# Step 4 ahead of the second dispatch table's turning, plain steps in one bank, and a last projection by partition halves

**Profile.** The page is one execution under the profiler, slowest core; times in us unless marked ns, Lnnn a source line. Parts: engine busy times, 40 slices in busy tenths (PEclk is TensorE's granted clock), DMA queues, the critical chain, the costliest instruction groups (busy, mean ns, idle before and its releaser), DMA issues.

```text
span 82.1 us, 1289 instructions; the slowest of 8 cores (80.3 to 82.1 us)
## 1 busy us (share of the span) xinstructions
PE 69.3 (85%) x378; PEld 33.2 (40%) x378; DVE 45.1 (55%) x176; ACT 31.9 (39%) x80; POOL 32.8 (40%) x58
## 2 busy tenths in 40 slices
PE   0019999978499999999499999999988999999950
PEld 0004666867376333363134244243323244344240
DVE  4688644532986979359705708537254318357320
ACT  6006432334031335654527426246261237037030
POOL 6156000202140260042899263059999996000000
PEclk9999999999999999999999999999999999999999
DMA  0510399760000000169611597999900000010002
GB/s 25 102 27 14 92 213 179 144 154 12 0 0 0 0 0 16 73 143 243 185 24 64 192 32 160 271 239 229 217 12 0 0 0 8 0 57 7 0 0 64
DMA packets 8359, 6.56 MB, mean 80 GB/s; under 512 B 3488, under 2 KB 6304, under 8 KB 8352
## 3 DMA queue, kind: packets, MB, share of 16 engines
q1 hardware_dynamic: 8192, 6.41, 36.2%
q10 hardware_dynamic: 160, 0.07, 0.3%
HBM read 6.14 MB, written 0.33 MB: 79 GB/s over the span
## 4 chain that ended last, share of the span: by engine, by line
PE 72%; POOL 8%; DVE 6%; DMA 4%; issue 4%; ACT 3%; SPq 0%; DVEq 0%; ACTq 0%; POOLq 0%
PE bank L811 18%; PE bank L846 12%; PE bank L819 11%; PE bank L693 8%; PE bank L816 4%; DMA xs<-in_x 4%; PE bank L833 4%; POOL y_buf L346 3%; POOL xd L341 3%; PE bank L797 2%; PE bank L720 2%; PE bank L708 2%; POOL y_buf L352 1%; PE bank L699 1%; PE bank L860 1%
## 5 line engine op out<-in xcount | busy, mean ns | idle before, releaser
L652 DVE TENSOR_TENSOR g_buf<-s_buf,bank 128x512 f32<-128x512 f32 x32 | 22.0, 688 | 20.5 <-ACT s_buf L445 19.2
L811 PE MATMUL bank<-xst,w_in 64*128 64x512 f32 x64 | 32.5, 642 | 0.0
L445 ACT ACTIVATE s_buf<-bank 128x512 f32<-128x512 f32 x32 | 19.1, 598 | 22.4 <-PE bank L811 22.4
L819 PE MATMUL bank<-xd,w_in 64*128 64x512 f32 x52 | 23.6, 606 | 0.5 <-POOL xd L341 0.5
L341 POOL TENSOR_TENSOR xd<-xst,disp 128x512 f32<-128x512 f32 x13 | 16.3, 1274 | 8.1 <-DMA disp<-dispatch 8.1
L811 PEld LDWEIGHTS bank<-xst,w_in 64*128 64x128 f32 x64 | 11.9, 199 | 11.4 <-issue 11.3
L846 PE MATMUL bank<-g_buf,w 128*64 128x512 f32 x52 | 12.5, 604 | 0.0
L819 PEld LDWEIGHTS bank<-xd,w_in 64*128 64x128 f32 x52 | 8.7, 186 | 5.0 <-issue 3.3
L816 PE MATMUL bank<-xst,w_in 64*128 64x512 f32 x12 | 8.2, 808 | 0.0
L708 PE MATMUL bank<-ident,xn 128*128 128x128 f32 x4 | 1.8, 463 | 5.9 <-DVE xn L549 5.9
L846 PEld LDWEIGHTS bank<-g_buf,w 128*64 128x64 f32 x52 | 3.2, 136 | 8.6 <-DVE g_buf L652 5.0
(11 more groups left out here) (111 smaller groups left out, 80.8 us busy)
## 6 DMA issues: line engine op xcount, KB each, us to landing
disp<-dispatch SPq DMA_DIRECT2D x14, 128.0 KB, 3.8
w_in<-in_L_ffn_w SPq DMA_DIRECT2D x4, 256.0 KB, 7.7
disp<-dispatch SPq DMA_DIRECT2D x2, 512.0 KB, 11.6
disp<-dispatch SPq DMA_DIRECT2D x2, 384.0 KB, 7.8
w<-in_L_ffn_w SPq DMA_DIRECT2D x1, 512.0 KB, 7.1
disp<-dispatch SPq DMA_DIRECT2D x2, 256.0 KB, 8.9
xs<-in_x SPq DMA_DIRECT2D x2, 128.0 KB, 2.8
out<-o_buf SPq DMA_DIRECT2D x1, 128.0 KB, 1.7
```

Of the source, the lines that this page charges most:

```text
L445: nc.scalar.activation(s_buf[:, done % S_BUFS, :], ps_h1[done % TRIPLE][:, :], ACT.Silu).then_inc(silu_done, 1)
L652: nc.vector.tensor_tensor(g_buf[:, n % G_BUFS, e, :], s_buf[:, done % S_BUFS, :], ps_h2[done % TRIPLE][:, :], ALU.mult).then_inc(hidden_ma ...
L811: nc.tensor.matmul(ps_h1[done % TRIPLE][:, :], w_in[halves[1 - e], k, e, :], xst[halves[1 - e], q, :], start=True, stop=True).then_inc(h1_ ...
L819: nc.tensor.matmul(ps_h2[done % TRIPLE][:, :], w_in[own, k, e, :], xd[own, (scaled(n) - 1) % XD_BUFS, :], start=True, stop=True).then_inc( ...
```

**Old kernel.**

| what | value |
|---|---|
| time, median of 3 runs | 83.46 us (83.14 to 83.88) |
| the profiled execution's own time | 83.87 us |
| its span, slowest core (all cores) | 82.1 us (80.3 to 82.1) |
| TensorE matmul busy | 69.3 us (85%) |
| VectorE, ScalarE, GpSimd busy | 45.1 us, 31.9 us, 32.8 us |
| share of the chain that ended last | PE 72%, POOL 8%, DVE 6%, DMA 4%, issue 4%, ACT 3% |
| granted TensorE clock | 1.0 of full speed in every slice |
| last projections, in the chain | 75.32 to 78.07 us, then ScalarE's copy from 78.09 |
| last VectorE addition | 79.67 to 79.96 us |

**Reference program.**

```python
logits = einsum('bsd,de->bse', x, gate_w) + gate_b        # x: layer-normed tokens, d = 64, 16 experts
probs = softmax(logits); top_probs, top_idx = top_k(probs, 2)
top_probs = top_probs / sum(top_probs)
dispatch = sum(one_hot(top_idx, 16) * top_probs[..., None], axis=-2)
h1 = einsum('bsd,edh->bseh', x, w1)
h2 = einsum('bsd,edh->bseh', x, w2)
hidden = silu(h1) * h2                                    # h = 128
expert_out = einsum('bseh,eho->bseo', hidden, w3)
t = t + einsum('bseo,bse->bso', expert_out, dispatch)
```

**Change tried.** Five things. TensorE expands step 4 before it turns the second table, with GpSimd's and ScalarE's orders to match. The three plain projections all use bank 6, each after the one before has been copied out. SyncE reads all parts of the first table, the plain steps' part last, before any of the second. GpSimd scales step 11 ahead of weighing the third plain step. The last step's two projections signal apart; ScalarE copies the upper 64 partitions and VectorE the lower 64, in two column halves, and the turning back is done for the upper and then for the lower partitions, accumulated in the same banks.

```diff
--- before.py
+++ after.py
@@ -191,7 +191,9 @@
         disp_in = [sems(f"disp_in{q}_", len(DISPATCH_PARTS[q])) for q in range(PAIRS)]
         h1_made, h2_made, silu_done, hidden_made, xd_made = sem("h1_made"), sem("h2_made"), sem("silu_done"), sem("hidden_made"), sem("xd_made")
         y_made, y_kept, weighed, summed = sem("y_made"), sem("y_kept"), sem("weighed"), sem("summed")
-        projected, acc_kept, acc_left, acc_right, acc_T, last_left, last_right = sem("projected"), sem("acc_kept"), sem("acc_left"), sem("acc_right"), sem("acc_T"), sem("last_left"), sem("last_right")
+        projected, projected_upper, projected_lower, acc_kept, acc_upper, upper_turned, acc_left, acc_right, acc_T, last_left, last_right = (
+            sem("projected"), sem("projected_upper"), sem("projected_lower"), sem("acc_kept"), sem("acc_upper"), sem("upper_turned"), sem("acc_left"), sem("acc_right"),
+            sem("acc_T"), sem("last_left"), sem("last_right"))
         o_half, o_made, o_left, o_right = sem("o_half"), sem("o_made"), sem("o_left"), sem("o_right")
         o_out = sems("o_out", PAIRS + 1)
 
@@ -233,8 +235,7 @@
 
         dispatch_psum = bank[7][0:E * J, 0:P]
 
-        def plain_psum(n):
-            return bank[6 + n // 2]
+        plain_psum = bank[6]
 
         acc_psum = [bank[6], bank[7]]
         ps_r = bank[6]
@@ -272,10 +273,8 @@
                     for two in range(2):
                         sp.dma_start(disp[halves[two], q, own, :], dispatch_v[two, q, own, :].partition_broadcast(HALF)).then_inc(disp_in[q][i], 16)
 
-            read_table(0, range(EP - PLAIN))
-            read_table(1, (0, 1))
-            read_table(0, (EP - PLAIN,))
-            read_table(1, (2, 3))
+            for q in range(PAIRS):
+                read_table(q, range(len(DISPATCH_PARTS[q])))
             sp.wait_ge(o_made, 1)
             sp.dma_start(out_v[:, 0, :], o_buf[:, 0, :]).then_inc(o_out[0], 16)
             sp.wait_ge(o_left, 1)
@@ -356,8 +355,9 @@
             weights(0)
             token_inverse(1, 0)
             scale(3)
+            scale(4)
             weights(1)
-            for n in range(4, EP):
+            for n in range(5, EP):
                 scale(n)
             scale(8)
             scale(9)
@@ -365,8 +365,8 @@
             weigh(1)
             scale(10)
             add(1)
+            scale(11)
             weigh(2)
-            scale(11)
             add(2)
             scale(12)
 
@@ -434,7 +434,7 @@
 
             def keep_plain(n):
                 act.wait_ge(y_made, n + 1)
-                nc.scalar.activation(y_buf[:, n, :], plain_psum(n)[:, :], ACT.Copy).then_inc(y_kept, 1)
+                nc.scalar.activation(y_buf[:, n, :], plain_psum[:, :], ACT.Copy).then_inc(y_kept, 1)
 
             def silu(n):
                 for e in range(2):
@@ -458,18 +458,17 @@
             keep_plain(1)
             share(1)
             silu(3)
+            silu(4)
             keep_dispatch(1)
             keep_plain(2)
-            silu(4)
             silu(5)
             for n in range(6, STEPS):
                 silu(n)
                 if n == 9:
                     act.wait_ge(projected, scaled(EP - 1))
                     nc.scalar.activation(acc[:, 0, :], acc_psum[0][:, :], ACT.Copy).then_inc(acc_kept, 1)
-            act.wait_ge(projected, scaled(STEPS - 1))
-            for own, kept in zip(columns, (acc_left, acc_right)):
-                nc.scalar.activation(acc[:, 1, own], acc_psum[1][:, own], ACT.Copy).then_inc(kept, 1)
+            act.wait_ge(projected_upper, 1)
+            nc.scalar.activation(acc[halves[0], 1, :], acc_psum[1][halves[0], :], ACT.Copy).then_inc(acc_upper, 1)
 
         @block.vector
         def _(dve):
@@ -681,6 +680,9 @@
                 if n == 13:
                     finish_first(0)
                     finish_first(1)
+            dve.wait_ge(projected_lower, 1)
+            for own, kept in zip(columns, (acc_left, acc_right)):
+                nc.vector.tensor_copy(acc[halves[1], 1, own], acc_psum[1][halves[1], own]).then_inc(kept, 1)
             for i, (turned, done) in enumerate(((last_left, o_left), (last_right, o_right))):
                 own = slice(i * J // 2 * C, (i + 1) * J // 2 * C)
                 dve.wait_ge(turned, 1)
@@ -824,26 +826,23 @@
 
                 if n == 0:
                     pe.wait_ge(logits_kept, 1)
-                elif n < PLAIN - 1:
+                else:
                     pe.wait_ge(y_kept, n)
-                else:
-                    pe.wait_ge(logits_kept, 2)
-                    pe.wait_ge(dT_kept, PAIRS)
                 for e in range(2):
-                    last = nc.tensor.matmul(plain_psum(n)[halves[e], :], w3[:, 2 * n + e, :], g_buf[:, n % G_BUFS, e, :], start=True, stop=True)
+                    last = nc.tensor.matmul(plain_psum[halves[e], :], w3[:, 2 * n + e, :], g_buf[:, n % G_BUFS, e, :], start=True, stop=True)
                 last.then_inc(y_made, 1)
 
             def project(n):
                 q, k = divmod(n, EP)
                 pe.wait_ge(hidden_made, 2 * n + 2)
+
                 if n == PLAIN:
-                    pe.wait_ge(y_kept, PLAIN - 1)
+                    pe.wait_ge(y_kept, PLAIN)
                 if n == EP:
-                    pe.wait_ge(y_kept, PLAIN)
                     pe.wait_ge(dT_kept, PAIRS)
                 begin = n in (PLAIN, EP)
                 for e in range(2):
-                    last = nc.tensor.matmul(acc_psum[q][halves[e], :], w3[:, 2 * k + e, :], g_buf[:, n % G_BUFS, e, :], start=begin, stop=(k == EP - 1))
+                    last = nc.tensor.matmul(acc_psum[q][halves[e], :], w3[:, 2 * k + e, :], g_buf[:, n % G_BUFS, e, :], start=begin, stop=(n == EP - 1))
                 last.then_inc(projected, 1)
 
             def untranspose():
@@ -852,13 +851,20 @@
                     last = nc.tensor.transpose(ps_r[:, j * P:(j + 1) * P], acc[:, 0, j * P:(j + 1) * P], ident[:])
                 last.then_inc(acc_T, 1)
 
-            def untranspose_last(i):
-
-                pe.wait_ge((acc_left, acc_right)[i], 1)
+            def project_last(half):
+
+                n = STEPS - 1
+                pe.wait_ge(hidden_made, 2 * n + half + 1)
+                nc.tensor.matmul(acc_psum[1][halves[half], :], w3[:, 2 * (EP - 1) + half, :], g_buf[:, n % G_BUFS, half, :],
+                                 start=False, stop=True).then_inc((projected_upper, projected_lower)[half], 1)
+
+            def untranspose_last(half, i):
+
                 for j in range(J // 2):
                     at = i * TOK // 2 + j * P
-                    last = nc.tensor.matmul(ps_last[i][:, j * C:(j + 1) * C], acc[:, 1, at:at + P], eye[:], start=True, stop=True)
-                last.then_inc((last_left, last_right)[i], 1)
+                    last = nc.tensor.matmul(ps_last[i][:, j * C:(j + 1) * C], acc[halves[half], 1, at:at + P], eye[halves[half], :],
+                                            start=(half == 0 and j == 0), stop=(half == 1 and j == J // 2 - 1))
+                return last
 
             pe.wait_ge(ident_ready, 1)
             pe.wait_ge(eyes_made, 5)
@@ -879,9 +885,9 @@
             logits(1)
             project_plain(1)
             expand(3)
+            expand(4)
             transpose_dispatch(1)
             project_plain(2)
-            expand(4)
             expand(5)
             project(3)
             project(4)
@@ -892,9 +898,19 @@
                 project(n)
                 if n == 12:
                     untranspose()
-            project(STEPS - 1)
-            untranspose_last(0)
-            untranspose_last(1)
+            project_last(0)
+            project_last(1)
+
+            pe.wait_ge(hidden_made, 2 * STEPS)
+            pe.wait_ge(acc_upper, 1)
+            for i in range(2):
+                untranspose_last(0, i).then_inc(upper_turned, 1)
+
+            pe.wait_ge(upper_turned, 2)
+            pe.wait_ge(acc_left, 1)
+            untranspose_last(1, 0).then_inc(last_left, 1)
+            pe.wait_ge(acc_right, 1)
+            untranspose_last(1, 1).then_inc(last_right, 1)
 
 
 _INS = ['x', 'L0_conv_w1', 'L0_conv_b1', 'L0_conv_w2', 'L0_conv_b2', 'L0_ffn_gate_w', 'L0_ffn_gate_b',
```

**Estimate beforehand.** TensorE was taken to set the pace, its queue full except for three holes. The terms -0.95 - 1.58 + 0.8 = -1.7 us took 83.46 to about 81.8 us, range 80.9 to 83.0.

**Outcome.** Change in run time: +2.5%.

The changed kernel took 85.65 us (median, 85.39 to 85.96) against 83.67 us for the kernel before in the same comparison: a ratio of 1.0246, with a 95% interval of 1.0178 to 1.0314. It is 2 us slower where 1.7 us faster had been forecast.

The account below looks back on a forecast made before the run.

Parts of the forecast that it names:

- the tail: Turning of the last sum by partition halves, 16 matmul instructions instead of 8, ends at 80.5 against 79.65: 0.8 us lost.
- The first hole: TensorE's 1.07 us of waits after step 3's expansion, to be filled by step 4's expansion: 0.95 us gained.
- The second hole: GpSimd's 4.27 us wait for the plain steps' part; reading it early starts weighing near 52 us: 1.58 us gained.
- the forecast's chain: First and second holes on the way to the last block: 0.95 us and 1.58 us gained.
- The forecast's rival: Plain part's traffic and later turning delay the second table, steps 8 to 11 wait 2.5 us: 84.1 us; slower 0.05.

**Why the forecast was wrong.**

**Main cause.** The kernel became 2 us slower through two losses that were run apart. With the new tail put alone into the kernel before, it took 85.42 against 83.96 us (ratio 1.0135, 1.1 us by the ratio). With all of the change but the tail it took 85.41 us (ratio 1.0150, 1.3 us). In the tail, the doubled turning (the last sum turned back to tokens by TensorE, once for each partition half) is the cost: with the split projection and copies kept and the turning made single again, the time was 84.12 us, ratio 0.9994. In the rest, the second dispatch table comes late: on the slowest core its write took 5.78 us instead of 1.80, because the reads moved ahead of it held the DMA engines, and the waits for it pay back more than was gained earlier.

**The first hole: right.** The forecast was that step 4's expansion fills the wait for the second table's weights and gains 0.95 us. The first accumulating projections begin 0.95 us earlier (mean of the eight cores 44.38 against 45.33 us). The forecast gave no working for 0.95 of the 1.07 us of waits, so the exact match is in part luck. And the date that counts later on comes from GpSimd.

**The second hole: this step failed.** The forecast was that reading the plain steps' part of the first table early would let the weighing begin near 52 us, since the part's 768 KB would move while the DMA queues idle, and that this gains 1.58 us. The wait for that part did vanish. What was missed is that ScalarE's 32 KB write of the second table has to pass at that moment. Before, it took 1.80 to 1.82 us; in the changed kernel it took 2.95 to 5.78 us. With only the order of reads changed and the write issued as early as before it took 5.52 to 6.48 us; with the order of reads restored and the write issued later, 1.80 to 1.95 us. So the reads in flight are its cause. The packets show how: on the slowest core of the changed kernel the 16 DMA engines were 99.5% busy with SyncE's reads for the first 2.5 us after the write's issue, and no packet of the write moved in them. The Trainium skill, DMA: Bandwidth & Descriptors, section "Issuing engines are not separate DMA queues", says that DMAs started from different engines run on the same 16 DMA engines and interleave. The trace agrees: from 44.6 to 46.0 us 75 packets of the write moved between 65 of the reads. The write's last five packets came later still, up to 47.05 us, with the reads' packets over by 45.64, and the landing was reported 0.8 us after them, where it was 0.35 us before.

The second table's first part then let GpSimd go on at 51.78 us on the slowest core, instead of 46.70 on the slowest core before. GpSimd scales steps 8 and 9 from this table before it weighs, so the weighing began at 52.03 to 54.83 us, on average 0.5 us earlier than before, but on the slowest core 0.6 us later. From the weighing to the last block of projections it is 21.0 us before and at least 20.6 us after, on every core: GpSimd starts one operation every 1.23 us there, and TensorE waits for the scaled tokens. The forecast wanted one distance between pairs of projections cut from 7.08 to 5.50 us and the others kept at 5.50. On the slowest core three of them became 6.99, 6.31 and 6.26 us: TensorE waited for GpSimd's scaling of steps 8 and 9, then of 11 and 13, so the slack of about 1 us that the forecast left to the scaling of steps 10 to 13 was not there. The early start is lost in these waits. The last block began 0.3 us later on the slowest core (75.53 against 75.25), though 0.9 us earlier on the median core. Where the second table came in time the forecast's chain held: on the one core that weighed at 52.03 us the last block began at 72.62, and 75.25 - 0.95 - 1.58 is 72.72. Three more cores weighed at 52.19 to 52.31 us but waited again, for the second table's third part, and began the last block at 73.24 to 74.19. And the time of a program on eight cores is the slowest core's.

By the ratio all but the tail costs 1.3 us (0.8 to 1.8), more than this one profiled execution shows. Each part of it costs alone, too. The order of reads alone gave a ratio of 1.0115 (1.0038 to 1.0191), and all but the tail and that order 1.0109 (1.0039 to 1.0178). The order of reads carries a second price, seen when the plain part was held until the write had landed: the write was quick (1.80 to 2.20 us), yet the second table's first part came 9.1 us after the first read was issued, and the time was 85.86 us. Whether the plain part comes ahead of the second table or behind its first two parts, something that GpSimd needs is late. The forecast's rival had named the second table's delay, as an unlikely way to 84.1 us. It should have been the main case: a slower kernel had a chance of 0.05, and the rival's 84.1 us is still under the 85.65 measured.

**The tail: right in kind, too small.** The forecast had 0.8 us lost: the turning of the upper half begins about 0.2 us earlier than the single one did (78.3 against 78.53), as its copy starts 0.4 us earlier, and the two turnings take 2.2 us. By the trace 1.41 us is lost on seven cores and 1.59 on the eighth. The two turnings took what was forecast, 2.23 us. The early start was the wrong term, since counted from the start of the last block the turning began 0.28 us later (3.56 against 3.28 us): the two projections into the two partition halves run side by side and end together, so ScalarE's copy of the upper half began at 78.35 and VectorE's of the lower at 78.40. Eight more matmul instructions added 1.13 us (2.23 against 1.10). The copies by halves added little: with them but a single turning the stretch from the last block to the last addition is 4.90 us instead of 4.71. The Trainium skill, TensorE: Matmul & The Clock Gate, section "LDWEIGHTS (loading the stationary operand)", says that the load takes its time by columns and not by the rows used. The trace agrees: eight loads of 64x128 took 0.96 us in the changed kernel, and eight of 128x128 took 0.97 us before. Halving the partitions halved nothing.

**What stays open.** Why the write's first packet waited 2.5 us on the slowest core, where on the other cores of the same execution it came 1.06 to 2.2 us after the issue, why its last five packets came about 1 us after the rest, and why its landing was then reported later than before, is not shown. The single bank for the plain steps and the new order of scaling were not run apart from the early expansion of step 4. Nor is it shown why the second table's parts came as late as they did when the plain part was read behind the write: for at least 1.9 us nothing moved, then only 100 GB/s. And the cores of one execution differ by up to 3 us in when they weigh, which no run here explains.

**What to carry to other kernels.**

An idle stretch of the DMA queues is not free if a small write that others wait for has to pass through it: look for the smallest transfer in the chain before a large one is moved ahead of it. Work gained on the busiest engine counts only if the engine that sets the next date (here GpSimd, 20.6 us or more from its weighing to the last block, on every core) moves too; find that constant distance first. Splitting a matmul by contraction rows into two passes doubles its instructions and their weight loads: 1.10 us became 2.23 us here, so it pays only if the first pass really starts earlier.

**What the runs showed of the hardware that was not expected.**

- A 32 KB write to DRAM took 1.80 us with few reads in flight, and 2.95 to 6.48 us beside 768 KB of reads issued from another engine.
- On the slowest core of the changed kernel the write moved no packet for 2.5 us while another queue's reads held the 16 engines at 99.5%; only then did the two interleave. With few reads in flight the first packet started 1.05 to 1.11 us after the issue.
- The last five packets of that write ended at 47.05 us, 1.4 us after the last packet of the reads, and the landing was reported at 47.84.
- Two reads of 384 KB, issued with no other transfer under way, moved no byte for 1.9 us, and then the engines moved 100 GB/s for 3 us; the same reads, issued behind others in the changed kernel, were moving when the rate was 212 GB/s (44 to 45 us).
- Two projections into the two partition halves of a bank, issued one after the other, ran side by side: with the doubled turning made single, the copies that wait for one each began at 78.12 and 78.17 us.
